# First batch's u in two PSUM banks, and its turn ahead of the scores of groups 4 and 5

**Profiler page.** One profiled execution on the slowest core, in us unless ns is written; L12 is line 12 of the kernel. 1 busy time (PEld: TensorE's weight loads), 2 busy tenths in 40 slices (PEclk: granted clock), 3 DMA queues, 4 the chain that ended last, 5 costly groups with the idle time before them and its releaser, 6 DMA issues.

```text
span 52.3 us, 1507 instructions; the slowest of 8 cores (51.4 to 52.3 us)
## 1 busy us (share of the span) xinstructions
PE 45.9 (88%) x644; PEld 30.6 (59%) x644; DVE 26.0 (50%) x59; ACT 26.1 (50%) x55; POOL 4.0 (8%) x15
## 2 busy tenths in 40 slices
PE   4999978999999699994999599999999999999700
PEld 4998355897878397872759353443544453666200
DVE  2554575895975969505408350089700336722310
ACT  4523510485675869559677824994096950000000
POOL 4740000000000029300000000000000000000000
PEclk9999999999999999999999999999999999999999
DMA  0696799999999999999999999997100000000131
GB/s 0 146 199 161 194 263 284 297 295 302 312 308 305 349 325 325 347 343 308 310 345 320 345 263 226 320 345 185 47 13 0 0 0 6 0 13 0 54 105 42
DMA packets 4263, 10.46 MB, mean 200 GB/s; under 512 B 480, under 2 KB 1632, under 8 KB 4000
## 3 DMA queue, kind: packets, MB, share of 16 engines
q1 hardware_dynamic: 4256, 10.36, 66.6%
HBM read 10.10 MB, written 0.26 MB: 198 GB/s over the span
## 4 chain that ended last, share of the span: by engine, by line
PE 72%; DMA 9%; DVE 5%; ACT 4%; SPq 2%; issue 2%
PE psum L804 19%; PE psum L830 10%; DMA wq_sb<-in_early 9%; PE psum L694 8%; PE psum L733 7%; PE psum L675 4%; PE psum L785 4%; PE psum L761 4%; PE psum L814 3%; PE psum L683 3%; PE psum L724 3%; PE psum L655 3%; ACT probs L303 2%; PE psum L776 1%; ACT shift L336 1%
## 5 line engine op out<-in xcount | busy, mean ns | idle before, releaser
L466 DVE TENSOR_REDUCE negmax<-psum 128x2 bf16<-128x512 f32 x16 | 10.0, 689 | 2.8 <-PE psum L694 2.8
L804 PE MATMUL psum<-w,x2T 128*32 128x352 f32 x128 | 10.5, 461 | 0.0
L303 ACT ACTIVATE probs<-psum 128x1024 f32<-128x1024 f32 x8 | 8.0, 1024 | 2.5 <-PE psum L733 2.5
L694 PE MATMUL psum<-ks,qm 32*128 32x256 f32 x64 | 6.5, 393 | 0.3 <-DVE qm L450 0.3
L804 PEld LDWEIGHTS psum<-w,x2T 128*32 128x32 f32 x128 | 3.9, 110 | 4.7 <-issue 3.8
L733 PE MATMUL psum<-qm,ks 32*128 32x256 f32 x64 | 6.0, 374 | 0.0
L501 DVE TENSOR_TENSOR hid<-sigm,psum 128x352 f32<-128x352 f32 x4 | 2.1, 518 | 7.2 <-ACT sigm L316 7.2
L622 PE MATMUL psum<-const-bfloat16-1.0 128*128 128x128 bf16 x38 | 4.2, 310 | 0.8 <-PEq L961 0.8
L694 PEld LDWEIGHTS psum<-ks,qm 32*128 32x128 f32 x64 | 4.3, 184 | 0.7 <-issue 0.5
L733 PEld LDWEIGHTS psum<-qm,ks 32*128 32x128 f32 x64 | 4.6, 185 | 0.1
L622 PEld LDWEIGHTS psum<-const-bfloat16-1.0 128*128 128x128 bf16 x38 | 4.0, 145 | 0.7 <-issue 0.7
(11 more groups left out here) (84 smaller groups left out, 60.4 us busy)
## 6 DMA issues: line engine op xcount, KB each, us to landing
w<-in_w SPq DMA_DIRECT2D x16, 352.0 KB, 6.8
w2a<-in_w2a SPq DMA_DIRECT2D x2, 1024.0 KB, 11.0
w2b<-in_w2b SPq DMA_DIRECT2D x2, 384.0 KB, 12.9
wo_sb<-in_wo SPq DMA_DIRECT2D x1, 384.0 KB, 6.6
out<-fin SPq DMA_DIRECT2D x2, 128.0 KB, 2.0
kin_sb<-in_early SPq DMA_DIRECT2D x1, 192.0 KB, 2.5
w_sb<-in_early SPq DMA_DIRECT2D x1, 192.0 KB, 4.6
x_sb<-in_early SPq DMA_DIRECT2D x1, 132.0 KB, 2.2
```

The lines of the kernel that those rows point to most:

```text
L303: act.activation(probs[:, n].rearrange("p i t r q -> p (i t r q)"), sT_ps[n].rearrange("p i c -> p (i c)"), ACT.Exp, scale=SCALE).then_inc ...
L466: dve.tensor_reduce(both, max_ps[u], AX_X, ALU.max, negate=True).then_inc(max_done, 1)
L694: last = pe.matmul(max_ps[u][:, r, :], qm[tile_rows(i), half, r, :], ks[tile_rows(i), b, g, :], start=True, stop=True)
L804: last = pe.matmul((gate_ps, up_ps)[t][n][rows, :], x2T[:, b, k, rows], w13[:, c, k, e, t, :], start=(k == 0), stop=(k == DT - 1))
```

**Timings so far.**

| | us |
|---|---|
| time, median of 3 runs | 54.05 (53.81 to 54.12) |
| time of the profiled execution | 54.09 |
| its span, slowest core | 52.3 (cores 51.4 to 52.3) |
| TensorE matmul busy | 45.9 (88%) |
| TensorE weight load busy | 30.6 (59%) |
| ScalarE busy | 26.1 (50%) |
| VectorE busy | 26.0 (50%) |
| GpSimd busy | 4.0 (8%) |

**Reference program.**

```python
xn = layernorm(x)                                  # (8, 256, 256)
q, k, v = xn @ Wq + bq, ctx @ Wk + bk, ctx @ Wv + bv   # split into 16 heads of 16
attn = softmax(q @ k.T / 4) @ v                    # per head, 256 keys
x = x + tanh(g_xattn) * (attn @ Wo + bo)
t = layernorm(x)                                   # 8 experts, 32 tokens of each batch to an expert
x = x + tanh(g_ffn) * ((silu(t @ w1[e]) * (t @ w3[e])) @ w2[e])
```

**Modification.** The u of the first batch is held in two banks: groups 0 and 1 in bank 7 as before, groups 2 and 3 in bank 5, behind the last maximum (`("max", 12)`). ScalarE copies the first half, VectorE the second. The fourth shift moves from bank 7 to bank 4, is turned in four column tiles, and its turn and the transposes of u stand ahead of the scores of groups 4 and 5; ScalarE copies the fourth shift ahead of `exp(4)`.

```diff
--- before.py
+++ after.py
@@ -118,13 +118,13 @@
             [("q", 0, 1), ("max", 7), ("sT", 0), ("sT", 2), ("sT", 4), ("sT", 7), ("up", 0), ("hT", 1), ("up", 2)],
             [("max", 3), ("v", 0), ("sT", 0), ("sT", 2), ("shift", 2), ("sT", 4), ("sT", 7), ("gate", 1),
              ("hT", 0), ("up", 3), ("down", 1)],
-            [("k", 0, 0), ("max", 1), ("max", 4), ("max", 10), ("max", 14), ("sT", 6), ("uT", 1), ("aT", 1),
+            [("k", 0, 0), ("max", 1), ("max", 4), ("max", 10), ("max", 14), ("shift", 3), ("sT", 6), ("uT", 1), ("aT", 1),
              ("down", 0)],
-            [("max", 2), ("shift", 0), ("max", 9), ("max", 12), ("sT", 6), ("up", 1)],
+            [("max", 2), ("shift", 0), ("max", 9), ("max", 12), ("u_last",), ("sT", 6), ("up", 1)],
             [("q", 0, 0), ("q", 1, 0), ("k", 1, 1), ("v", 1), ("max", 8), ("max", 13), ("uT", 0), ("gate", 3),
              ("hT", 2)],
             [("xT_half", 0), ("xT", 1), ("k", 1, 0), ("max", 6), ("max", 11), ("shift", 1), ("max", 15), ("u", 0),
-             ("shift", 3), ("aT", 0), ("gate", 0)],
+             ("aT", 0), ("gate", 0)],
         ]
 
 
@@ -147,6 +147,7 @@
         sT_at = [[tile in held for held in TENANTS].index(True) for tile in (("sT", n) for n in range(N))]
         sT_ps = [psum[:, at:at + 2, :] for at in sT_at]
         u_ps = [bank("u", b).rearrange("p (g q) -> p g q", g=NG) for b in range(NB)]
+        u_last_ps = bank("u_last").rearrange("p (g q) -> p g q", g=NG)
         uT_ps = [bank("uT", b) for b in range(NB)]
         aT_ps, wo_ps, x2T_ps, down_ps = ([bank(kind, b)[:, 0:D] for b in range(NB)]
                                          for kind in ("aT", "wo", "x2T", "down"))
@@ -182,6 +183,7 @@
         max_scores, max_done = sem("max_scores"), sem("max_done")
         shift_done, shift_ready = sems("shift_done", NH), sems("shift_ready", NH)
         sT_done, exp_done, pv_done, u_copied = sems("sT_done", N), sems("exp_done", N), sem("pv_done"), sems("u_copied", NB)
+        u_last_copied = sem("u_last_copied")
         uT_done, rden_done, attn_ready = sems("uT_done", NB), sems("rden_done", NB), sems("attn_ready", NB)
         aT_done, aT_ready, wo_done, x1_ready = (sems(name, NB) for name in ("aT_done", "aT_ready", "wo_done", "x1_ready"))
 
@@ -341,9 +343,14 @@
                 act.activation(v_sb[:, b, :, :, 0:DK], v_ps[b].rearrange("p (t h d) -> p t h d", t=KT, h=H), ACT.Copy)\
                     .then_inc(v_ready[b], 1)
 
-            def copy_u(b):
-                act.wait_ge(pv_done, NG * (b + 1))
-                act.activation(u_sb[:, b], u_ps[b], ACT.Copy).then_inc(u_copied[b], 1)
+            def copy_first_u():
+
+                act.wait_ge(pv_done, NG // 2)
+                act.activation(u_sb[:, 0, 0:NG // 2], u_ps[0][:, 0:NG // 2], ACT.Copy).then_inc(u_copied[0], 1)
+
+            def copy_second_u():
+                act.wait_ge(pv_done, NG * NB)
+                act.activation(u_sb[:, 1], u_ps[1], ACT.Copy).then_inc(u_copied[1], 1)
 
             def copy_x2T(b):
                 act.wait_ge(x2T_done[b], 1)
@@ -387,15 +394,15 @@
             exp(2)
             exp(3)
             copy_shift(2)
-            copy_u(0)
+            copy_first_u()
+            copy_shift(3)
             exp(4)
-            copy_shift(3)
             exp(5)
             exp(6)
             exp(7)
             log2(0)
             inv_std2(0)
-            copy_u(1)
+            copy_second_u()
             copy_x2T(0)
             sigmoid_exp(0)
             copy_aT(1)
@@ -464,6 +471,10 @@
 
                 both = negmax[:, half].rearrange("p r i c -> p (r i c)")[:, i * SLOT:P + i * SLOT + PAR:P + 1]
                 dve.tensor_reduce(both, max_ps[u], AX_X, ALU.max, negate=True).then_inc(max_done, 1)
+
+            def copy_last_u():
+                dve.wait_ge(pv_done, NG)
+                dve.tensor_copy(u_sb[:, 0, NG // 2:NG], u_last_ps[:, NG // 2:NG]).then_inc(u_last_copied, 1)
 
             def invert(b):
                 dve.wait_ge(uT_done[b], 1)
@@ -572,6 +583,7 @@
             two_max(14)
             two_max(13)
             two_max(12)
+            copy_last_u()
             invert(0)
             divide(0)
             copy_aT(0)
@@ -639,6 +651,8 @@
                         elif kind == "hT":
                             need(hT_ready[n[0]][0])
                             need(hT_ready[n[0]][1])
+                        elif kind == "u_last":
+                            need(u_last_copied)
                         else:
                             released = {"xT_half": xT_ready, "v": v_ready, "shift": shift_ready, "sT": exp_done,
                                         "u": u_copied, "uT": attn_ready, "aT": aT_ready, "wo": x1_ready,
@@ -756,9 +770,12 @@
                 if group == 0:
                     need(v_ready[b])
                     after_tenant("u", b)
+                if n == NG // 2:
+                    after_tenant("u_last")
+                into = u_last_ps if n in range(NG // 2, NG) else u_ps[b]
                 for t in range(KT):
                     for j in range(QUAD):
-                        last = pe.matmul(u_ps[b][tile_rows(j), group, :], v_sb[:, b, t, QUAD * group + j, :],
+                        last = pe.matmul(into[tile_rows(j), group, :], v_sb[:, b, t, QUAD * group + j, :],
                                          probs[:, n, j // PAR, t, j % PAR, :], start=(t == 0), stop=(t == KT - 1))
                 last.then_inc(pv_done, 1)
 
@@ -766,6 +783,8 @@
                 need(u_copied[b])
                 after_tenant("uT", b)
                 for g in range(NG):
+                    if b == 0 and g == NG // 2:
+                        need(u_last_copied)
                     last = pe.transpose(uT_ps[b][:, g * P:(g + 1) * P], u_sb[:, b, g, :], ident[:])
                 last.then_inc(uT_done[b], 1)
 
@@ -859,9 +878,9 @@
             turn_shift(2, QUAD)
             weigh_values(2)
             weigh_values(3)
+            turn_shift(3, QUAD)
+            transpose_u(0)
             score_two(4, 5)
-            transpose_u(0)
-            turn_shift(3)
             transpose_attn(0)
             score_two(6, 7)
             project_out(0, QUAD)
```

**Outcome.** Run time went up by 1.6%.

| | before | changed |
|---|---|---|
| time, median of 6 runs | 53.91 us (53.70 to 54.12) | 54.74 us (54.60 to 54.93) |
| ratio to before, 95% interval | | 1.016 (1.0129 to 1.0191) |
| span of the profiled execution, slowest core | 52.3 us | 52.9 us |
| spans of the eight cores | 51.4 to 52.3 us | 52.0 to 52.9 us |
| TensorE busy | 45.9 us (88%) | 46.5 us (88%) |

The changed kernel is 1.6% slower, 0.83 us. The prediction had 54.3 us, with 54.7 as the upper end.

The account below looks back on a forecast made before the run. TensorE sets the pace: its 0.79 us gap goes, but three waits (last maximum, half copy, exp(4)) end the scores at 26.7 against 26.46, about 0.25 us longer in sum; predicted 54.3 us, range 53.9 to 54.7.

Parts of the forecast that it names:

- The gap ahead of the turn of attn: TensorE's 0.79 us idle ahead of attn's transposes goes, as VectorE inverts and divides under the scores of groups 4 and 5.
- The wait for the last maximum: Values of group 2 wait for u's second bank, reduced at 21.67, and start near 21.73 instead of 21.31, 0.42 us later.
- The half copy: VectorE copies u's second half from PSUM once the values of group 3 end near 22.60; a 128x256 pass takes 0.42 us.
- The last two transposes: Behind VectorE's copy, near 23.10, about 0.22 us as half of 0.44; scores of 4 and 5 then begin near 23.35.
- The wait for exp(4): Group 7's scores need exp(4)'s banks; TensorE, at group 6 near 25.05, stands until about 25.68, exp(4) ending near 25.62.
- the projection would clear exp(5): The output projection also needs exp(5), whose end near 26.65 just clears before the scores end at 26.7.
- The remaining additions and scores: Behind the exp(4) wait, half the shift additions take 0.17 us and the scores 0.86, ending at 26.7 against 26.46 before.

**Why the direction was right and the size was not.**

**The main cause.** The change makes one serial path of the last values, the copy of u, its transposes, the scores of groups 4 and 5, exp(4) and the scores of group 7, which use the banks of exp(4); and the bank that it chose puts a wait for the last maximum at the head of this path. In the traces the scores of 4 and 5 begin 1.61 us later (3.61 us after the first values in place of 2.00), the stretch from there to the output projection is shorter by 0.71 (3.56 in place of 4.27), and 0.90 us are left over, which the layer norm and all behind it pass on; the time rose by 0.83 us, 1.6%. The larger part is the wait for the last maximum: with the second half of u in a bank that was free, and the rest of the change as it is, 0.63 of the 0.90 us came back and the time was 54.11 us against 53.98 (+0.24%, interval -0.07 to 0.54%). With the wait and both banks kept, but the order of before, the trace lost 0.56 us and the time 0.94%, so the order adds 0.34 us to it.

**What exp(4) costs.** The shorter stretch is a gain and a loss. From the first shift additions to the turn of attn it takes 1.19 us in place of 2.74, since the transposes of u, the fourth shift's turn and the wait ahead of the turn of attn are gone from it: 1.55 us won. From the first additions of group 6 to the projection it takes 2.00 us (27.01 less 25.01) in place of 1.18 (26.39 less 25.21), since the additions of group 7 wait for exp(4): 0.82 us lost, though only 0.43 show as idle time. With exp(4) cut to half, the changed kernel lost 0.42 us less in the trace and took 54.37 us, and the kernel before gained 0.06 us in the trace and nothing in time (53.87 against 53.90).

**The gap ahead of the turn of attn.** The prediction said that 0.79 us of idle time would go, as VectorE would invert and divide under the scores of 4 and 5. It went: attn was ready at 24.26 (23.84 and 0.42) and its turn began at 24.64, straight behind the scores. The reason was only half told. Before, VectorE ended its division at 24.71, and ScalarE's copy of the fourth shift, which stood behind exp(4) and whose bank the turned attn takes, ended at 24.72 (24.34 and 0.38); the profile names the copy. The gap goes because the change moves both: with exp(4) cut to half in the kernel before, the copy ended at 24.48, and 0.70 us of the gap stayed for the division.

**The wait for the last maximum.** The prediction put it at 0.42 us, and the trace has 0.42 of idle time. What it left out is the overlap that a stop takes away: it had the 32 matmuls behind the wait add 0.87 us, as in an unbroken stream, and they added 1.12.

**The half copy.** It was said to take 0.42 and did. The last two transposes were put at half of the 0.44 of four; they took 0.44.

**What the two banks are worth.** This the prediction didn't ask. With the order changed and one copy of u, the scores of 4 and 5 begin 3.60 us after the first values (54.79 us against 53.98); with two banks and a free one for the second half, 2.98; with the bank behind the last maximum, 3.61. So the two banks save 0.62 us behind the new order: 0.17 of it is the shorter copy, 0.22 are two transposes that no longer stand behind it, and 0.23 is the fourth shift's turn, which runs under the copy. The bank that was chosen takes it all back. With the order of before, where the scores don't wait for the copy, the banks with this wait only cost: 54.41 against 53.98 us.

**The wait for exp(4).** Its place was foreseen, and that the projection would clear exp(5). The remaining additions and scores were put at 0.17 and 0.86 us; the additions took 0.39.

**The step that failed** is the same in three terms of the sum: pieces that stand behind a wait were priced by what they add in an unbroken stream, two of them by half of that (the 32 matmuls of the values 0.87 us, two transposes 0.22 as half of 0.44, two shift additions 0.17 as half of 0.33). The chain has 1.12, 0.44 and 0.39 for them. The misses are 0.25, 0.22 and 0.22 us, together 0.69, and account for what lies between the forecast of about 0.25 us and the 0.90 in the trace. Halving was wrong by itself, for most of such a piece doesn't shrink with the count: two additions take 0.38 us from start to end and four 0.40, two transposes 0.44 and four 0.66. The timeline of the kernel before had the right prices: 1.06, 0.41 (the two transposes of attn at 24.86) and 0.38 (two additions at 18.95) add 0.59 us to the forecast's 0.25. So the time was 54.74 us, beyond the range of 53.9 to 54.7 around 54.3.

The page "TensorE: Matmul & The Clock Gate" of the Trainium skill, section "Single matmul latency", gives a single bf16 matmul over the full array at full clock a fixed part of about 166 ns beside its columns. The pieces here are mostly f32 and of other shapes, and counted 0.22 to 0.25 us more behind a stop than the prediction had them, at a granted clock of 1.000; the page and the rows agree in kind.

**Not settled.** Whether 0.27 us of the trace also stand in the time with the second half of u in a free bank, since 0.24% has an interval from -0.07 to 0.54%. No run has two banks, the order of before and no wait for the last maximum, so what the new order and the two banks cost without that wait is known only for both together, as those 0.27 us.

**What to carry to other kernels.**

Before moving work ahead to fill a gap of TensorE, list what hangs on the work that is pushed back: here exp(4), whose banks the scores of group 7 need, was free by 0.8 us before the change and late by 0.43 after it. Look as closely at the bank that a moved tile is given: the same half of u waited 0.42 us behind the last maximum and not at all in a bank that had long been read, 0.63 us of the trace. And count a stop as its length and the overlap that it takes away: price every piece that will stand right behind a new wait from the start of its first instruction to the end of its last in the timeline (here 1.06 to 1.08 us for 32 matmuls), not by what it adds to the chain in a stream (0.87), and never a part of a group by its share of the count.

**What the runs showed of the hardware.**

Scores of one group, 8 matmuls of 32 rows over 64 of TensorE's rows, took 0.86 us alone, and 16 interleaved with those of another group, which use the other 64 rows, took 0.86 us too. With the output projection put between the two groups, the second one cost 1.2 us more, and this undid a gain of 0.82 us at the projection. The page "TensorE: Matmul & The Clock Gate" of the Trainium skill, section "Part 3: Packing small matmuls — row/col tiling", says that the array can be addressed in tiles of 32x32 and that several matmuls then run in it at the same time; the rows agree. No run here puts the two groups straight behind each other without alternating.

Two transposes of 128x128 f32 take 0.44 us from the first start to the last end and four 0.66, so each further one costs 0.11 and 0.22 are fixed, worked out from these two. Cut from 1024 to 512 columns, ScalarE's exp went from 1.02 to 0.60 us, so by the same working 0.18 of the 1.02 us are a fixed part (twice 0.60 less 1.02).
